# LN1 under the projections and a head's split on GpSimd, in an AdaLN block with attention and a mixture of experts

## The edit

LN1 of batch b+1 moves, on VectorE, from heads 2 to 8 of batch b's attention to chunks 4 to 11 of batch b's projections; GpSimd's inverse deviation moves with it. ScalarE copies a head's output out of PSUM as fp32 into a new tile with two slots, and GpSimd makes both f16 halves from it; PE waits for the copy before it reuses the PSUM bank. The probabilities get three buffers in place of four, which makes room for the new tile. The router's four products per batch become one with a broadcast operand.

```diff
     RSLOTS = 4
+    PSLOTS = 3
     STAGES = 4
...
         v_lo = sb("v_lo", [128, TT, NKV * HD], f16, p1)
-        pr = sb("pr", [128, GRP, PW], fp32, p1)
+        pr = sb("pr", [128, PSLOTS, PW], fp32, p1)
         pt_hi = sb("pt_hi", [128, 2, PW], f16, p1)
...
+        head = sb("head", [128, 2, S], fp32, p1)
         hm_b = sb("hm_b", [128, TT, W], fp32, p1)
...
-        wst = [pr[:, :, :].rearrange("p a b -> p (a b)")[:, 6 * D:6 * D + NPROJ],
+        wst = [pr[:, :, :].rearrange("p a b -> p (a b)")[:, 0:NPROJ],
                xs[:, TT:TT + NPROJ // D, :].rearrange("p a b -> p (a b)")]
...
         wmod_st = qk_lo[:, 0:12, :].rearrange("p a b -> p (a b)").bitcast(fp32)
-        mrow = pr[0:B, :, :].rearrange("p a b -> p (a b)")[:, 0:6 * D]
+        mrow = rt1[0:B, :, :].rearrange("p a b -> p (a b)")[:, 0:6 * D]
         mneg = v_hi[0:B, :, :].rearrange("p a b -> p (a b)").bitcast(fp32)[:, 0:D]
...
         pv_product, head_hi_set = sem("pv_product"), sem("head_hi_set")
+        head_evacuated = sem("head_evacuated")
         head_lo_set = sem("head_lo_set")
...
+        def ln1_s(b):
+            return b if b < 2 else 2 * b - 2
+
+        def ln2_s(b):
+            return min(2 * b + 3, B + b)
+
         def rows_bank(n, m):
...
                     w = 128 * (i + 1)
-                    p = pr[:, slot, P_AT[i]:P_AT[i] + w]
+                    p = pr[:, h % PSLOTS, P_AT[i]:P_AT[i] + w]
                     if q == 0:
...
+            def split_head(b, h):
+
+                H = b * NH + h
+                pool.wait_ge(head_evacuated, H + 1)
+                nc.gpsimd.tensor_copy(qk_hi[:, NKV + h, :], head[:, h % 2, :]).then_inc(head_hi_set, 1)
+                pool.wait_ge(head_hi_set, H + 1)
+                nc.gpsimd.tensor_tensor(qk_lo[:, NKV + h, :], head[:, h % 2, :], qk_hi[:, NKV + h, :],
+                                        ALU.subtract).then_inc(head_lo_set, 1)
+
             def begin_scatter(b):
...
                     rope_sum(b, n)
+                    if n == 4 and b + 1 < B:
+                        inverse_std(ln1_s(b + 1))
                     if n == 16:
...
                         normalise(b, h + AHEAD)
+                    split_head(b, h)
                     if b > 0:
                         if h == 0:
-                            inverse_std(ln2_n(b - 1))
+                            inverse_std(ln2_s(b - 1))
                         if h == 2 and b > 1:
...
                     if b + 1 < B:
-                        if h == 3:
-                            inverse_std(ln1_n(b + 1))
                         if h > NH - NKV:
...
                     act.wait_ge(max_ready, H * TT + M_READY[i])
-                    nc.scalar.activation(pr[:, slot, P_AT[i]:P_AT[i] + w], ps[:, bank, col:col + w], ACT.Exp,
+                    nc.scalar.activation(pr[:, h % PSLOTS, P_AT[i]:P_AT[i] + w], ps[:, bank, col:col + w], ACT.Exp,
                                          bias=negm[:, slot, i:i + 1],
...
-            def head_hi(b, h):
+            def head_out(b, h):
                 act.wait_ge(pv_product, b * NH + h + 1)
-                nc.scalar.activation(qk_hi[:, NKV + h, :], ps[:, 6 + h % 2, :], ACT.Copy,
-                                     scale=1.0 / PSCALE).then_inc(head_hi_set, 1)
+                if b > 0 or h > 1:
+                    act.wait_ge(head_lo_set, b * NH + h - 1)
+                nc.scalar.activation(head[:, h % 2, :], ps[:, 6 + h % 2, :], ACT.Copy,
+                                     scale=1.0 / PSCALE).then_inc(head_evacuated, 1)
...
                         exps(b, h + AHEAD, STRIPS[:3])
-                    head_hi(b, h)
+                    head_out(b, h)
                     if h + AHEAD < NH:
...
-                dve.wait_ge(mean_var, ln1_n(b) + 1)
+                dve.wait_ge(mean_var, ln1_s(b) + 1)
                 dve.wait_ge(rows_a_loaded, b * 16 + 16)
-                if b > 1:
-                    dve.wait_ge(ln2_scaled, (b - 1) * TT)
+                if b > 2:
+                    dve.wait_ge(ln2_scaled, (b - 2) * TT)
                 nc.vector.scalar_tensor_tensor(xn[:, i, :], xs[:, b * TT + i, :], mv[:, i, 0:1], rows_a[:, 1, :],
...
                 dve.wait_ge(ln1_scaled, b * TT + i + 1)
-                dve.wait_ge(rstd_set, ln1_n(b) + 1)
+                dve.wait_ge(rstd_set, ln1_s(b) + 1)
                 nc.vector.scalar_tensor_tensor(hm_a[:, i, :], xn[:, i, :], rstd[:, i:i + 1], rows_a[:, 0, :],
...
-                dve.wait_ge(mean_var, ln2_n(b) + 1)
-                dve.wait_ge(rstd_set, ln2_n(b) + 1)
+                dve.wait_ge(mean_var, ln2_s(b) + 1)
+                dve.wait_ge(rstd_set, ln2_s(b) + 1)
                 nc.vector.tensor_scalar(xn[:, i, :], xs[:, b * TT + i, :], mv[:, i, 0:1], rstd[:, i:i + 1],
...
-                n = ln2_n(b)
+                n = ln2_s(b)
                 dve.wait_ge(mean_var, n + 1)
...
-            def head_lo(b, h):
-                dve.wait_ge(head_hi_set, b * NH + h + 1)
-                nc.vector.scalar_tensor_tensor(qk_lo[:, NKV + h, :], ps[:, 6 + h % 2, :], 1.0 / PSCALE,
-                                               qk_hi[:, NKV + h, :], ALU.mult, ALU.subtract).then_inc(head_lo_set, 1)
-
             def residual(b):
...
                     rot_products(b, n)
+                    if b + 1 < B:
+                        if n == 4:
+                            if b == 0:
+                                dve.wait_ge(x_loaded, 16)
+                            statistics(ln1_s(b + 1), (b + 1) * TT)
+                        if 8 <= n < 8 + TT:
+                            modulate_first_rest(b + 1, n - 8)
+                        if 7 <= n < 7 + TT:
+                            modulate_first(b + 1, n - 7)
                     if n == 16:
...
                         inverse(b, h + AHEAD)
-                    head_lo(b, h)
                     if before:
...
                             dve.wait_ge(x_updated, 2 * b)
-                            statistics(ln2_n(b - 1), (b - 1) * TT)
+                            statistics(ln2_s(b - 1), (b - 1) * TT)
                         if h in (1, 2):
...
                     if after:
-                        if h == 2:
-                            if b == 0:
-                                dve.wait_ge(x_loaded, 16)
-                            statistics(ln1_n(b + 1), (b + 1) * TT)
-                        if 5 <= h < 5 + TT:
-                            modulate_first_rest(b + 1, h - 5)
-                        if 4 <= h < 4 + TT:
-                            modulate_first(b + 1, h - 4)
                         if h > NH - NKV:
...
                 dve.wait_ge(route_step, b * ROUTE + 3)
-                for i in range(TT):
-                    last = nc.vector.tensor_scalar(prob[:, i, 0:E], ex[:, i, 0:E], lsum[:, 2, i:i + 1], None, ALU.mult)
-                last.then_inc(route_step, 1)
+                nc.vector.tensor_tensor(prob[:, :, 0:E], ex[:, :, 0:E], lsum[:, 2, :].unsqueeze(2).to_broadcast([128, TT, E]),
+                                        ALU.mult).then_inc(route_step, 1)
                 dve.wait_ge(route_step, b * ROUTE + 4)
...
                 if n in (7, 8) and b > 0:
-                    pe.wait_ge(head_lo_set, b * NH + n - 8)
+                    pe.wait_ge(head_evacuated, b * NH + n - 8)
                 pe.wait_ge(rows_t_lo, ln1_n(b) * 2 + 2)
...
                         last = nc.tensor.transpose(ps[:, bank, col + (i - j) * 128:col + (i - j + 1) * 128],
-                                                   pr[:, h % GRP, at:at + 128], ident[:, :])
+                                                   pr[:, h % PSLOTS, at:at + 128], ident[:, :])
                     if j != 1:
...
                 if h > 1:
-                    pe.wait_ge(head_lo_set, H - 1)
+                    pe.wait_ge(head_evacuated, H - 1)
                 else:
...
                     if ln2 or ln1 or before and h in (LN2_AT + 2, LN2_AT + 5):
-                        pe.wait_ge(head_lo_set, b * NH + h)
+                        pe.wait_ge(head_evacuated, b * NH + h)
                     if ln2:
```

## What the kernel has to compute

```python
mod = (_silu(L0_c) @ L0_wmod).reshape(L0_c.shape[0], 6, 1, -1)
sa, ca, ga, sb, cb, gb = (mod[:, 0], mod[:, 1], mod[:, 2], mod[:, 3], mod[:, 4], mod[:, 5])
...
h = _layernorm(x, axis=-1) * (1 + ca) + sa
x = x + ga * _L0_attn_ref(h, L0_attn_Wq, L0_attn_Wk, L0_attn_Wv, L0_attn_Wo)
h = _layernorm(x, axis=-1) * (1 + cb) + sb
x = x + gb * _L0_ffn_ref(h, ...)
...
# in _L0_attn_ref
q = _rope(q)
k = _rope(k)
...
scores = jnp.einsum('bhqd,bhkd->bhqk', q, k) * scale
scores = jnp.where(causal[None, None], jnp.float32(-jnp.inf), scores)
attn = jax.nn.softmax(scores, axis=-1)
out = jnp.einsum('bhqk,bhkd->bhqd', attn, v)
out = out.transpose(0, 2, 1, 3).reshape(B, S, NUM_HEADS * HEAD_DIM)
return out @ Wo.T
```

## Where the time went without the edit

| | |
|---|---|
| time, median of 3 | 1568.07 us (1568.01 to 1568.53) |
| profiled execution | 1568.9 us, span 1567.3 us |
| PE busy | 1330.4 us (85%) |
| VectorE (DVE) busy | 1309.1 us (84%) |
| ScalarE (ACT) busy | 787.5 us (50%) |
| GpSimd (POOL) busy | 859.2 us (55%) |
| chain that ended last | PE 38%, DVE 24%, ACT 16%, issue 11%, POOL 7% |

### Its profile

How to read it: one execution, slowest core, us unless ns; L and a number is a source line. 1 busy time by engine, 2 the same in 40 slices (tenths; PEclk the granted TensorE clock), 3 DMA queues, 4 the chain that set the end, 5 groups by cost and what they waited for, 6 DMA issues and landing times.

```text
span 1567.3 us, 29633 instructions
## 1 busy us (share of the span) xinstructions
PE 1330.4 (85%) x9791; PEld 910.6 (58%) x9791; DVE 1309.1 (84%) x3120; ACT 787.5 (50%) x2179; POOL 859.2 (55%) x1058
## 2 busy tenths in 40 slices
PE   3589998899989898988998899889998619999960
PEld 1246665565656565655665666556565508888850
DVE  6689878988988888989889887898788478999968
ACT  3167536644762576266526753764476324444430
POOL 0365457466646665566557565746665141155555
PEclk7899999999999999999999999999999859999985
DMA  6620230033004101410240023003230163344437
GB/s 225 183 52 7 48 89 5 27 89 74 25 15 112 45 24 31 106 35 25 60 101 11 31 75 88 17 9 102 61 123 27 59 187 99 79 127 124 129 100 267
DMA packets 78640, 121.32 MB, mean 77 GB/s; under 512 B 11695, under 2 KB 49714, under 8 KB 77372
## 3 DMA queue, kind: packets, MB, share of 16 engines
q1 hardware_dynamic: 66588, 96.18, 22.8%
q0 software_dynamic: 7680, 19.06, 3.6%
q10 hardware_dynamic: 4224, 4.19, 0.8%
HBM read 49.96 MB, written 29.57 MB: 51 GB/s over the span
## 4 chain that ended last, share of the span: by engine, by line
PE 38%; DVE 24%; ACT 16%; issue 11%; POOL 7%; DMA 2%; POOLq 1%; SPq 1%; DVEq 0%
PE ps L1228 11%; ACT pr L663 11%; PE ps L1230 11%; PE ps L1229 11%; POOL results L615 5%; DVE negm L902 4%; PE ps L1324 4%; DVE qk_lo L889 2%; ACT qk_hi L675 2%; ACT pt_hi L670 1%; DVE bst L780 1%; DVE v_lo L894 1%; DVE qk_lo L918 1%; DVE hm_a L801 1%; DVE xn L808 1%
## 5 line engine op out<-in xcount | busy, mean ns | idle before, releaser
L529 POOL TENSOR_TENSOR pr<-pr,rinv 128x512 f32<-128x512 f32 (+3 forms) x512 | 366.2, 745 | 280.8 <-DVE rinv L907 280.8
L663 ACT ACTIVATE pr<-ps,negm 128x512 f32<-128x512 f32 (+3 forms) x512 | 267.5, 536 | 151.6 <-DVE negm L902 150.4
L519 POOL TENSOR_TENSOR rt<-rt 128x512 f32<-128x512 f32 x160 | 216.6, 1361 | 185.7 <-DMA rt<-turn 184.9
L670 ACT ACTIVATE pt_hi<-ps 128x512 f16<-128x512 f32 (+1 forms) x384 | 175.5, 529 | 127.7 <-PE ps L1324 126.7
L1228 PE MATMUL ps<-qk_hi 128*128 128x512 f16 (+3 forms) x512 | 158.7, 310 | 75.7 <-ACT pr L663 69.4
L902 DVE TENSOR_REDUCE negm<-ps 128x1 f32<-128x512 f32 (+3 forms) x512 | 221.8, 477 | 0.0
L913 DVE SCALAR_TENSOR_TENSOR pt_lo<-ps,pt_hi 128x512 f16<-128x512 f32 (+1 forms) x384 | 213.8, 588 | 3.5 <-ACT pt_hi L670 3.5
L649 ACT CAST qk_hi<-rt 128x512 f16<-128x512 f32 x160 | 98.5, 622 | 222.7 <-POOL rt L519 222.7
L1324 PE MATMUL ps<-ident,pr 128*128 128x128 f32 x1280 | 168.2, 280 | 15.7 <-DVE pt_lo L913 13.7
L889 DVE TENSOR_TENSOR qk_lo<-rt,qk_hi 128x512 f16<-128x512 f32 x160 | 148.5, 928 | 29.1 <-ACT qk_hi L649 29.1
L1324 PEld LDWEIGHTS ps<-ident,pr 128*128 128x128 f32 x1280 | 144.7, 145 | 24.4 <-issue 15.3
(11 more groups left out here) (196 smaller groups left out, 3189.0 us busy)
## 6 DMA issues: line engine op xcount, KB each, us to landing
rt<-turn SPq DMA_DIRECT2D x320, 128.0 KB, 2.3
xt<-expert_in SPq DMA_DIRECT2D x80, 130.0 KB, 2.1
yk<-results SPq DMA_DIRECT2D x16, 512.0 KB, 6.8
stage<-w_t SPq DMA_DIRECT2D x4, 1408.0 KB
expert_in<-hm_b SPq DMA_DIRECT2D x8, 512.0 KB, 5.2
xt<-expert_in SPq DMA_DIRECT2D x32, 128.0 KB, 2.2
out<-yo ACTq DMA_DIRECT2D x8, 512.0 KB, 5.2
xs<-x SPq DMA_DIRECT2D x1, 3584.0 KB, 13.1
```

The source lines that it names most:

```text
L519: nc.gpsimd.tensor_tensor(rt1[:, r, :], rt1[:, r, :], rt2[:, r, :], ALU.subtract).then_inc(qk_rotated, 1)
L529: last = nc.gpsimd.tensor_tensor(p, p, rinv[:, slot, i:i + 1].to_broadcast([128, w]), ALU.mult)
L663: nc.scalar.activation(pr[:, slot, P_AT[i]:P_AT[i] + w], ps[:, bank, col:col + w], ACT.Exp, bias=negm[:, slot, i:i + 1], accum_out=rsum[:, ...
L670: nc.scalar.activation(pt_hi[:, h % 2, at:at + w], ps[:, bank, 0:w], ACT.Copy, scale=PSCALE).then_inc(probs_t_hi, 1)
```

## Timing with the edit

Slower: a run takes 2.3% more time than it did.

The changed kernel takes 1604.79 us (1602.91 to 1605.63) against 1568.04 us: ratio 1.0233, 95% interval 1.0217 to 1.0249, slower by 36.8 us.

A forecast was written before the change was run, and what follows sets the result against it. VectorE was taken to set attention's pace and to be nearly full in projections. Six batches lose 4 us each, the first breaks even, the last gains about 4; 11 of the 20 us counted: 1579 us, range 1545 to 1610.

The forecast's parts named there:

- discount because the losses overlap: Whole kernel: delayed chunks and GpSimd's late splits partly overlap, so only 11 of the 20 us net loss were counted.
- Plain heads gain about 0.6 us.: Attention heads without GpSimd extras: GpSimd needs 4.8 us a head against a former VectorE pace of 5.5 us.
- Cost of the split on GpSimd: Each attention head: subtract 1.27 us, copy put at 0.6 us, with the handshake 2.0 us a head.
- 3 us a batch gained over heads 0 to 12.: Attention, heads 0 to 12: a net gain of 3 us a batch, though heads with GpSimd extras have no slack.
- 2 us lost in the last three heads.: End of attention: five scatters, three rope sums and three splits make some 15 us on GpSimd, losing 2 us a batch.
- 5 us a batch for LN1 in the projections.: Projections: seven more us of LN1 don't fit VectorE's 1.6 us of slack, so 5 us a batch charged.
- First and last batch: First batch breaks even, having no GpSimd extras; the last, with no LN1 ahead of it, gains about 4 us.
- The strongest way to the other side: VectorE binds all attention, GpSimd's lag is absorbed; 9 us a batch realised, 5 paid, about 1540 us; faster given 0.33.

## Review

### Why the prediction was right on the sign and wrong on the size

The main cause of the measured 1604.8 us against 1568.0 us is the head's split on GpSimd. With the split alone put back on ScalarE and VectorE the kernel took 1545.4 us, so the split costs 59 us, and the rest of the change (LN1 under the projections, one router product, three probability buffers) gains about 22 us against before. With LN1 alone put back into the heads and the split left on GpSimd it took 1607.0 us, 39 us over before: with the split on GpSimd, the move of LN1 gains only 2 us. The router product and the three buffers were not run by themselves, so their part in the 22 us is not known.

The 59.6 us between the profiled spans of the changed kernel and of the one with the split put back divide into 29.4 us in the projection phases (from the output of head 15 to that of the next batch's head 0), 28.5 us in the attention phases (from head 0 to head 15) and 1.8 us ahead of the first head.

Held against the terms of the forecast, in us of the span (minus is a gain):

| term | forecast | measured |
|---|---|---|
| attention of batches 1 to 6 | -6 | -9.8 |
| projections of batches 1 to 6, charged to LN1 | +30 | +32.2 |
| first batch (ahead of its first head, and its attention) | 0 | +6.1 |
| last batch (projections and attention) | -4 | +7.8 |
| after the last head | none | -2.4 |
| discount because the losses overlap | -9 | none |
| sum | +11 | +34 |

The size was missed in the discount and in the first and last batch. The largest term, the projections, came out near its number, but from another cause, which is luck.

- **Sign and range.** The forecast was 1579 us in a range of 1545 to 1610 us. The time lies in the range and the sign is right, but 11 us of loss were forecast and 37 us came.

- **"Plain heads gain about 0.6 us."** True to the number, for the wrong part of the change. The step from head 5 to 6 took 5.5 us before, 5.1 us changed, and 5.1 us too with the split put back. With the split on GpSimd and LN1 back in the heads it took 5.5 us, as before. So the gain is LN1's, and the 0.66 us of low half taken off VectorE in each head buys nothing in this step in either layout. I added up the relief of VectorE without asking at what point the next limit takes over. The trace before showed it in batch 7, whose heads hold no LN1: these steps took 5.1 us there with the split still on ScalarE and VectorE.

- **Cost of the split on GpSimd.** Forecast 2.0 us a head, measured 0.61 + 1.16 us and two short gaps, 1.8 to 1.9 us. This term was right. The Trainium skill, GPSIMD Engine Reference, section Engine selection, says that two-input elementwise operations are about twice as slow there as on VectorE and one-input ones roughly at line rate. The trace agrees: the subtract took 1.16 us for 512 columns, 1.8 times the 0.66 us of VectorE's low half, and the cast 0.61 us.

- **"3 us a batch gained over heads 0 to 12."** Near right in size: from head 0 to head 12, batches 1 to 6 gained 2.6 us each, and 5.4 us each with the split put back. What the split gave away is where PE waits for GpSimd inside the phase: GpSimd modulates LN2's rows in heads 2 and 3, behind the normalisation and the split of the head, and PE's transposes of these rows in heads 4 and 5 waited 21.2 us in all, 14 times, where the trace before has no such wait. These waits are the larger part of the 28.5 us that the split costs the attention phases. The steps from head 3 to 4 and 4 to 5 take 6.8 and 7.2 us, against 5.5 us each with the split put back. The same work on a tile that nobody reads, in heads 0 to 12 of the kernel with the split put back, gave 6.4 to 6.6 and 7.2 us and cost 24.6 us.

- **"2 us lost in the last three heads."** This step of the mechanism failed most. Inside those heads only about 0.9 us is lost, and that comes with the work in the heads ahead of them: spare work in heads 0 to 12 gave the same loss, spare work in heads 13 to 15 none. But GpSimd has three splits, five scatters (indirect DMAs that it issues) and three rope sums queued in those three heads, and the rope sums belong to the next batch's first chunks. In batch 3 the second of them started 7.2 us behind head 15 instead of 4.1 us, the third 11.7 instead of 6.9 us. The delay runs through the high half, the low half and the reuse of the four slots that the rope chunks take in turn, to PE, and the late sums run beside VectorE's low halves and slow them. The projection phases are 29.4 us longer than with the split put back. It was charged to the heads where the work stands and not to the phase that waits for its results, and it was then held to overlap with the other losses.

- **"5 us a batch for LN1 in the projections."** The sum of the projections came out near it, 4.5 to 7.4 us for each of batches 2 to 7, from another cause. With the split put back and LN1 still there they grew by 0 to 2.9 us, 7.4 us over batches 2 to 6. Moving five scatters out of the last three heads, with LN1 and all splits in place, brought the projections of batches 2 to 6 from 353.3 to 324.4 us (321.1 us before) and the kernel to 1569.8 us. VectorE busy 20.4 of 22.0 us was read as demand, but in that stretch its low-half subtract took up to 1.8 us where it met GpSimd's rope sum, and 0.68 us alone; over its eight subtracts that is nearly 4 of the 20.4 us. Before the change (start us, us):

```profile
641.70 0.68 DVE L889 TENSOR_TENSOR qk_lo<-rt,qk_hi 128x512 f16<-128x512 f32 x1
...
653.76 1.27 POOL L519 TENSOR_TENSOR rt<-rt 128x512 f32<-128x512 f32 x1 [1.82 <-DMA rt<-turn]
...
653.79 1.78 DVE L889 TENSOR_TENSOR qk_lo<-rt,qk_hi 128x512 f16<-128x512 f32 x1
```

- **"The losses overlap, so 11 of the 20 us."** They add up, and more. The split costs 24.8 us in the projections of batches 2 to 6 with LN1 there, and 19.3 us without; LN1 costs 12.9 us with the split and 7.4 us without. The chain after the change shows the order: GpSimd up to 655 us, then VectorE's rope, low-half and LN1 steps up to 675 us, then PE. The likely reason is that both draw on the same slack of VectorE. The discount had the wrong sign.

- **First and last batch.** I held that the first breaks even. It lost 8.9 us ahead of its first head and gained 2.8 us in its attention: its projections have no output projection of a former batch between the chunks, VectorE waits for only some 2.5 us in their last 50 us before the change, and LN1 comes on top in full. With LN1 back in the heads the first head came at 108.8 us. The last batch was to gain 4 us and lost 7.8 us, 3.3 us in its attention and 4.5 us in its projections, which hold no LN1 but follow a late GpSimd (with the split put back they took 64.2 us, as before).

- **The strongest way to the other side.** 1540 us was forecast if GpSimd's lag is absorbed. With the split put back, so that there is no added lag, the kernel takes 1545 us. The nearness is luck: that case booked 9 us a batch gained in attention and 5 us paid in the projections, and this kernel gained 5.4 us and paid 1.5 us, and it leaves out the half of the change that the case had booked as relief.

What stays open: how much of the loss in the projections is waiting for the late sums and how much is VectorE slowed beside them. Also open is why projection phases differ within one execution. With the split put back, the three of 66.0 to 67.1 us follow a second rope sum that starts 3.8 to 4.4 us behind head 15, and the two of 64.2 and 64.5 us one at 2.7 to 2.8 us, so the same lag seems at work. But with the five scatters moved one phase took 67.2 us behind a sum at 1.9 us, and in the changed kernel they take 69.4 to 71.6 us behind the same 7.1 us.

### What to carry to other kernels

Work that moves to an engine with much idle time is to be priced at the places where that engine is late already, and at what stands behind it in its queue, up to the next phase; the share of idle time (45% here) says nothing of that. Before relief of a busy engine is booked, look for a stretch that already runs without part of the load taken away (here batch 7, whose heads have no LN1 and took 5.1 us where others took 5.5 us): its pace shows the next limit. And when an engine is short of time in one place and idle in another, moving its own work in time may be worth as much as handing work over: five scatters a batch issued later were worth 35 us here, and no run tried them later with the split put back.

### What the runs showed of the hardware

- A cast of 128x512 fp32 to f16 took GpSimd 0.61 us and a subtract with an f16 operand 1.16 us, less than the 1.27 us of a subtract of two fp32 tiles of that size.
- VectorE operations with two SBUF inputs stretch when they meet GpSimd's: the low half of a rope chunk took 0.68 us alone, 1.7 to 1.8 us beside one rope sum of 1.27 us and 2.6 us beside two in a row, and LN1's steps of 256 columns 0.48 us alone and up to 1.5 us. The rope products, with one input in PSUM, stayed at 0.68 to 0.69 us beside it. The Trainium skill, GPSIMD Engine Reference, section Specifications, names such contention for VectorE instructions with two SBUF inputs; the trace agrees, with these numbers.
- Issuing an indirect DMA held GpSimd's queue for 1.0 to 1.3 us, with a gap of 0.16 to 0.30 us ahead of it.
- On GpSimd, 21 spare pairs of operations of 1.8 us, whose results nobody reads, cost 17.8 us, nearly half of their 38 us of busy time. No engine waits for their results, so the cost is the time they hold GpSimd and what they slow on VectorE.
